# Decoder layer: the last token of a tile taken apart, 16-bit integers for rounding, the convolution's bias in silu, and copies moved to ScalarE and GpSimd

### What does this kernel compute?

```python
def act_quant(x):                  # one scale per token, over the whole width
    scale = 127.0 / clip(max(abs(x), -1), 1e-05)
    return clip(round(x * scale), -128, 127) / scale
def weight_quant(w):               # one scale per matrix
    scale = 1.0 / clip(mean(abs(w)), 1e-05)
    return clip(round(w * scale), -1, 1) / scale
# x: 512 tokens x 256 on each core, in three residual steps
q, k, v = layernorm(x) @ Wq, layernorm(x) @ Wk, layernorm(x) @ Wv      # 16 heads of 16
A = tril((q * 16**-0.5) @ k.T) ** 2                                    # each head, causal
x = x + ((A @ v) / (A.sum(-1) + 1e-5)) @ Wo
h = layernorm(x) @ ctx.T                                               # ctx: 512 x 256
x = x + (gelu(h) * h) @ ctx
h = act_quant(layernorm(x)) @ weight_quant(w1).T                       # 512 x 1024
h = silu(conv3(h, conv_w) + conv_b)                                    # 3 taps along the tokens, each channel alone
x = x + act_quant(h) @ weight_quant(w2).T
```

### Which lines change?

Four things are changed, and the order of the calls on every engine with them.

- Edge tokens: the last token of tiles 0, 1 and 2 (`EDGES` = 3) no longer belongs to its tile. The tiles are finished with 127 rows (`inner`), as soon as their own window is convolved. The three edge tokens get a maximum, scale, down product and store of their own at the end. `x2` of them is fetched by three small transfers. Each tile's store is two transfers, of rows 0 to 111 and of the rest.
- Rounding: the product with the scale is written as int16 (`xq_whole`, `hidden_whole`), then copied to bf16. The weights are scaled into int16 and clipped in one pass.
- Bias: the bias matmuls and all that prepared them go; silu adds the bias of each block of 128 channels, and so is called once per block instead of once per two blocks (32 calls instead of 16). The swapped taps are copied on the chip instead of loaded.
- Engines: ScalarE does the bf16 copies of tiles 0 to 2 and scales their down products; GpSimd adds `x2` to them, and computes the per-token factors `sdq3` and `sdq4`.

`BY_PEAKS` is empty, so `hidden_peaks`, `token_max` and `peaks_transpose` of the full diff are never called.

```diff
...
-    UP_STEPS, DOWN_STEPS = 5, 3
+    UP_STEPS, DOWN_STEPS = 4, 2
+    BY_PEAKS = ()
+    EDGES = T - 1
+    SPREAD = 112
+    HALF_ROWS = [(t, h) for t in range(T) for h in range(2)]
+    BY_SCALAR = ((0, 0), (0, 1), (1, 0), (1, 1), (2, 0), (2, 1))
+    BY_VECTOR = [x for x in HALF_ROWS if x not in BY_SCALAR]
...
+        def inner(t):
+            return P if t == T - 1 else P - 1
...
-            sp.dma_start(cw_swapped[0:Q, :, :], conv_w[Q:P]).then_inc(conv_loaded, 16)
-            sp.dma_start(cw_swapped[Q:P, :, :], conv_w[0:Q]).then_inc(conv_loaded, 16)
...
+            for t in range(EDGES):
+                sp.wait_ge(x2_ready, t + 1)
+                sp.dma_start(edge_x2[t:t + 1, :], x2[P - 1:P, t, :]).then_inc(edge_x2_loaded, 16)
             for t in range(T):
-                sp.wait_ge(out_ready, t + 1)
-                sp.dma_start(rows(out, t, 1), y[:, t:t + 1, :]).then_inc(rows_stored, 16)
-            sp.wait_ge(rows_stored, 16 * T)
+                sp.wait_ge(out_ready[t], 1)
+                if t == T - 1:
+                    sp.wait_ge(edge_out_ready, 1)
+                    sp.dma_start(out[P - 1:L - P:P, :], edge_y[:, :]).then_inc(rows_stored, 16)
+                for a, e in ((0, SPREAD), (SPREAD, inner(t))):
+                    sp.dma_start(out[t * P + a:t * P + e, :], y[a:e, t, :]).then_inc(rows_stored, 16)
+            sp.wait_ge(rows_stored, 16 * (2 * T + 1))
...
+            def add_down(t):
+                n = inner(t)
+                pool.wait_ge(down_scaled[t], 1)
+                pool.tensor_tensor(y[0:n, t, :], down_rows[0:n, t, :], x2[0:n, t, :], ALU.add).then_inc(out_ready[t], 1)
+            def undo_of_edges():
+                pool.wait_ge(edge_clipped_ready, 1)
+                pool.wait_ge(mean_ready[1], 1)
+                pool.tensor_scalar(edge_undo[:, :], edge_clipped[:, :], wmean[0:EDGES, 1:2], 1.0 / 127.0, ALU.mult,
+                                  ALU.mult).then_inc(edge_undo_ready, 1)
...
-                raw = w_raw[:, w * KD * F:(w + 1) * KD * F]
-                act.activation(raw, raw, ACT.Identity, scale=wscale[:, w:w + 1],
-                               bias=magic[:, 0:1]).then_inc((quantise_up, quantise_down)[w], 1)
+                act.activation(w_whole[w], w_raw[:, w * KD * F:(w + 1) * KD * F], ACT.Copy,
+                               scale=wscale[:, w:w + 1]).then_inc((quantise_up, quantise_down)[w], 1)
             def round_rows(t):
                 act.wait_ge(row_scale_ready, t + 1)
-                act.activation(xn3[:, t, :], xn3[:, t, :], ACT.Identity, scale=rsc3[:, t:t + 1],
-                               bias=magic[:, 0:1]).then_inc(row_rounded, 1)
+                act.activation(xq_whole[:, t, :], xn3[:, t, :], ACT.Copy, scale=rsc3[:, t:t + 1])\
+                    .then_inc(row_rounded, 1)
...
             def silu(w, c, b, bank):
                 a, e = WINDOW[w]
                 act.wait_ge(conv_in_psum, CONVOLVED.index((w, c)) + 1)
-                if (w, c, b) == (0, 0, 0):
-                    act.wait_ge(quantise_up, UP_STEPS)
-                    act.wait_ge(quantise_down, DOWN_STEPS)
+                if w == 0 and b == 0:
+                    act.wait_ge((quantise_up, quantise_down)[c], 1)
+                    if c == 0:
+                        act.wait_ge(conv_loaded, 32)
                 fs = bank_blocks(w, c, b)
-                act.activation(act_out[:, fs[0]:fs[-1] + 1:2, a:e], bank_view(bank, w, c, b),
-                               ACT.Silu).then_inc(silu_ready, 1)
+                for n, f in enumerate(fs):
+                    ins = act.activation(act_out[:, f, a:e], bank_view(bank, w, c, b)[:, n, :], ACT.Silu,
+                                         bias=cb[:, f:f + 1])
+                ins.then_inc(silu_ready, 1)
+            def round_hidden(t, h):
+                a, e = t * P, t * P + inner(t)
+                act.wait_ge(hidden_scaled, 2 * t + h + 1)
+                act.activation(hq[:, 4 * h:4 * h + 4, a:e], hidden_whole[:, 4 * h:4 * h + 4, a:e],
+                               ACT.Copy).then_inc(hq_ready_by_scalar, 1)
+            def scale_down(t, bank):
+                n = inner(t)
+                act.wait_ge(down_in_psum, t + 1)
+                act.wait_ge(token_undo_ready, t + 1)
+                act.activation(down_rows[0:n, t, :], psum[0:n, bank, 0:D], ACT.Copy,
+                               scale=sdq4[0:n, t:t + 1]).then_inc(down_scaled[t], 1)
+            def load_silu_table():
+                act.activation(table_probe[:, :], ones[:, 0:1], ACT.Silu)
...
+            load_silu_table()
+            silu(0, 0, 0, 4)
+            silu(0, 0, 1, 7)
+            round_rows(2)
+            silu(0, 1, 0, 6)
+            silu(0, 1, 1, 5)
+            silu(1, 0, 0, 7)
+            xqT_copy(2, 6)
+            silu(1, 0, 1, 4)
+            xn2T_copy(3, 7)
             gelu(3, 0, 5)
-            round_rows(1)
-            xqT_copy(0, 7)
-            gelu(3, 1, 4)
-            xqT_copy(1, 7)
-            round_rows(2)
-            silu(0, 0, 0, 6)
-            silu(0, 0, 1, 4)
-            silu(0, 1, 0, 1)
-            silu(0, 1, 1, 2)
-            silu(1, 0, 0, 6)
-            xqT_copy(2, 5)
-            silu(1, 0, 1, 7)
-            silu(1, 1, 0, 4)
-            silu(1, 1, 1, 2)
+            s2B_copy(0, 4)
+            gelu(3, 1, 6)
+            silu(1, 1, 0, 6)
+            round_hidden(0, 0)
+            round_hidden(0, 1)
             round_rows(3)
-            s2B_copy(0, 7)
+            silu(1, 1, 1, 4)
             silu(2, 0, 0, 5)
+            silu(2, 0, 1, 0)
             xqT_copy(3, 4)
-            silu(2, 0, 1, 2)
             silu(2, 1, 0, 6)
             silu(2, 1, 1, 1)
-            s2B_copy(1, 6)
+            s2B_copy(1, 1)
             silu(3, 0, 0, 4)
-            silu(3, 0, 1, 1)
+            silu(3, 0, 1, 0)
+            round_hidden(1, 0)
             silu(3, 1, 0, 7)
-            silu(3, 1, 1, 5)
-            s2B_copy(2, 6)
-            s2B_copy(3, 6)
+            silu(3, 1, 1, 6)
+            s2B_copy(2, 5)
+            round_hidden(1, 1)
+            scale_down(0, 0)
+            round_hidden(2, 0)
+            scale_down(1, 6)
+            s2B_copy(3, 5)
+            round_hidden(2, 1)
+            edge_scales_copy(6)
+            scale_down(2, 5)
...
-            def cap_weights(w):
-                sem_w, dst = ((quantise_up, w_part),
-                              (quantise_down, w_dn_q[:, :, :].rearrange("p f n -> p (f n)")))[w]
-                dve.wait_ge(sem_w, 1)
-                dve.tensor_scalar(dst, w_raw[:, w * KD * F:(w + 1) * KD * F], MAGIC + 1.0, -MAGIC, ALU.min,
-                                  ALU.add).then_inc(sem_w, 1)
-            def floor_up():
-                src = w_part.rearrange("p (k g e h c) -> p k g e h c", k=KD, e=2, h=2, c=Q)
+                dve.tensor_scalar(w_whole[w], w_raw[:, w * KD * F:(w + 1) * KD * F], wscale[:, w:w + 1], None,
+                                  ALU.mult).then_inc((quantise_up, quantise_down)[w], 1)
+            def clip_up():
+                src = w_whole[0].rearrange("p (k g e h c) -> p k g e h c", k=KD, e=2, h=2, c=Q)
                 dst = w_up_q[:, :, :].rearrange("p k (g e h c) -> p k g e h c", e=2, h=2, c=Q)
-                dve.wait_ge(quantise_up, 2)
+                dve.wait_ge(quantise_up, 1)
                 dve.tensor_scalar(dst[:, :, :, 0, :, :].rearrange("p k g h c -> p (k g) (h c)"),
                                   src[:, :, :, 0, :, :].rearrange("p k g h c -> p (k g) (h c)"),
-                                  -1.0, None, ALU.max).then_inc(quantise_up, 1)
+                                  1.0, -1.0, ALU.min, ALU.max).then_inc(quantise_up, 1)
                 for h in range(2):
                     dve.tensor_scalar(dst[:, :, :, 1, 1 - h, :].rearrange("p k g c -> p (k g) c"),
                                       src[:, :, :, 1, h, :].rearrange("p k g c -> p (k g) c"),
-                                      -1.0, None, ALU.max).then_inc(quantise_up, 1)
-            def floor_down():
-                dve.wait_ge(quantise_down, 2)
-                flat = w_dn_q[:, :, :].rearrange("p f n -> p (f n)")
-                dve.tensor_scalar(flat, flat, -1.0, None, ALU.max).then_inc(quantise_down, 1)
+                                      1.0, -1.0, ALU.min, ALU.max).then_inc(quantise_up, 1)
+            def clip_down():
+                dve.wait_ge(quantise_down, 1)
+                dve.tensor_scalar(w_dn_q[:, :, :].rearrange("p f n -> p (f n)"), w_whole[1], 1.0, -1.0,
+                                  ALU.min, ALU.max).then_inc(quantise_down, 1)
...
-                dve.tensor_scalar(xq[:, t, :], xn3[:, t, :], -MAGIC, None, ALU.add).then_inc(xq_ready, 1)
+                dve.tensor_copy(xq[:, t, :], xq_whole[:, t, :]).then_inc(xq_ready, 1)
...
+            def swap_taps():
+                dve.wait_ge(conv_loaded, 32)
+                for b in range(2):
```

(224 more changed lines are left out.)

510 lines of the change are left out of this document (230 added, 280 removed).

### What did one profiled run look like?

The page is one execution under the profiler, slowest core; times in us unless marked ns, Lnnn a source line. Parts: engine busy times, 40 slices in busy tenths (PEclk is TensorE's granted clock), DMA queues, the critical chain, the costliest instruction groups (busy, mean ns, idle before and its releaser), DMA issues.

```text
span 94.8 us, 3151 instructions; the slowest of 8 cores (93.3 to 94.8 us)
## 1 busy us (share of the span) xinstructions
PE 88.0 (93%) x1345; PEld 74.9 (79%) x1345; DVE 55.9 (59%) x152; ACT 49.3 (52%) x93; POOL 26.0 (27%) x61
## 2 busy tenths in 40 slices
PE   4978999999799999999999999999999999997870
PEld 4958877798587787887889988988899889895540
DVE  1165739030034510279406999999951979999990
ACT  2424485786585997966991514273728061321100
POOL 6747270049896209103002042240200000000000
PEclk9999999999999999999999999999999999999999
DMA  1989997960000000000000000000000000001004
GB/s 33 230 144 276 319 353 188 251 207 17 0 3 0 0 7 0 0 7 7 0 7 0 0 0 0 0 0 7 7 0 7 0 7 0 7 0 51 4 3 166
DMA packets 4798, 5.47 MB, mean 58 GB/s; under 512 B 688, under 2 KB 4272, under 8 KB 4784
## 3 DMA queue, kind: packets, MB, share of 16 engines
q1 hardware_dynamic: 4240, 4.75, 16.9%
q10 hardware_dynamic: 544, 0.52, 2.8%
HBM read 4.75 MB, written 0.52 MB: 56 GB/s over the span
## 4 chain that ended last, share of the span: by engine, by line
PE 63%; SPq 11%; DMA 9%; DVE 7%; POOL 4%; issue 2%; DVEq 0%
PE psum L924 18%; PE psum L1101 11%; DMA cb<-conv_b 9%; PE psum L995 8%; PE psum L1042 7%; PE psum L975 7%; POOL A L269 3%; SPq L236 3%; PE psum L1110 3%; DVE act_out L751 3%; PE psum L929 2%; SPq L239 2%; PE psum L1004 2%; PE psum L1092 2%; DVE mx L730 1%
## 5 line engine op out<-in xcount | busy, mean ns | idle before, releaser
L395 ACT ACTIVATE A<-psum 128x1024 f32<-128x1024 f32 x20 | 19.5, 1025 | 5.6 <-PE psum L975 5.6
L258 POOL TENSOR_TENSOR rs<-mv,neg_half 128x1 f32<-128x1 f32 x12 | 6.7, 558 | 31.4 <-DVE mv L593 31.4
L1101 PE MATMUL psum<-hs,diags 64*64 64x128 f32 (+2 forms) x384 | 11.8, 268 | 0.0
L975 PE MATMUL psum<-qT,kT 32*128 32x256 f32 x160 | 11.5, 399 | 0.0
L1101 PEld LDWEIGHTS psum<-hs,diags 64*64 64x64 f32 x384 | 10.4, 133 | 0.0
L995 PE MATMUL psum<-A,V 128*32 128x128 f32 x320 | 9.9, 274 | 0.5 <-POOL A L269 0.5
L995 PEld LDWEIGHTS psum<-A,V 128*32 128x32 f32 x320 | 8.5, 110 | 2.0 <-POOL A L269 1.1
L269 POOL TENSOR_SCALAR_AFFINE_SELECT A<-A 128x1024 f32<-128x1024 f32 x8 | 8.7, 1094 | 3.2 <-ACT A L395 3.2
L975 PEld LDWEIGHTS psum<-qT,kT 32*128 32x128 f32 x160 | 7.5, 184 | 2.1 <-issue 1.1
L935 PE MATMUL psum<-ones 128*128 128x128 f32 x36 | 7.1, 365 | 2.0 <-POOL ones L320 1.2
L924 PE MATMUL psum<-xn2T,ctxT 128*128 128x128 f32 x64 | 8.7, 278 | 0.0
(11 more groups left out here) (110 smaller groups left out, 155.5 us busy)
## 6 DMA issues: line engine op xcount, KB each, us to landing
act_out<-w_up SPq DMA_DIRECT2D x1, 1024.0 KB, 11.3
act_out<-w_down SPq DMA_DIRECT2D x1, 1024.0 KB, 10.3
wqk_raw<-w_qk ACTq DMA_DIRECT2D x2, 256.0 KB, 4.9
ctxT<-ctx_cols SPq DMA_DIRECT2D x1, 512.0 KB, 11.2
ctxR<-ctx_rows SPq DMA_DIRECT2D x1, 512.0 KB, 12.6
out<-xn SPq DMA_DIRECT2D x4, 128.0 KB, 1.9
x_in<-x SPq DMA_DIRECT2D x2, 128.0 KB, 3.9
x_in<-x SPq DMA_DIRECT2D x1, 256.0 KB, 7.4
```

Source lines behind the costliest of these rows:

```text
L258: pool.tensor_tensor(rs[n][:, t:t + 1], mv[n][:, t, 1:2], neg_half[:, t:t + 1], ALU.pow).then_inc(rstd_ready[n], 1)
L395: act.activation(A[:, c % RING, 2 * h:2 * h + 2, :, :, :].rearrange("p r m e n -> p (r m e n)"), psum[:, 2 * h:2 * h + 2, :].rearrange("p ...
L975: ins = pe.matmul(psum[:, r, m * 2 * P:(m + 1) * 2 * P], kT[row:row + ROWS, j, m, :], qT[row:row + ROWS, t, m, :, :].rearrange("p e t -> p ...
L1101: ins = pe.matmul(bank_view(bank, w, c, b)[col:col + Q, n, :], diags[row:row + Q, f, tap, :], hs[row:row + Q, f, a + tap:e + tap], start=F ...
```

### What were the times without the change?

| | |
|---|---|
| median of 3 runs | 97.79 us (97.64 to 109.5) |
| the profiled execution | 96.65 us |
| its span, slowest core (core 1) | 94.8 us |
| spans of the eight cores | 93.3 to 94.8 us |
| mean granted TensorE clock, core 1 | 0.998 |
| busy: PE, DVE, ACT, POOL | 88.0, 55.9, 49.3, 26.0 us |
| DVE busy in 50 to 60, 60 to 70 us | 9.10, 9.53 us |
| DVE busy in 70 to 78, 78 to 86, 86 to 95 us | 4.63, 7.67, 6.42 us |
| PE busy in 78 to 86, 86 to 95 us | 8.00, 4.83 us |
| ACT busy in 60 to 70, 70 to 78, 78 to 86 us | 5.23, 3.90, 2.05 us |
| DMA read and written on core 1 | 4.75 and 0.52 MB |
| chain that ended last, share of the span | PE 63%, SPq 11%, DMA 9%, DVE 7%, POOL 4% |

### Did it help?

Run time went up by 3.6%.

The changed kernel took 101.09 us, against 97.43 to 97.79 us for the kernel before on the same chip: a ratio of 1.0357, 95% interval 1.0312 to 1.0402, so 3.6% slower. Every ratio here leaves out runs in which two or more cores hold a granted clock of about 0.81 from some 12 us to the end, and runs over 1.5% above the fastest of the same kernel. Two runs of the changed kernel remain, of 101.09 and 101.11 us. In the first the eight spans were 95.5, 95.3, 94.0, 96.1, 94.9, 99.4, 96.1 and 94.3 us, and the mean granted clock of the core with 99.4 us was 0.966. In the second the slowest core took 99.4 us as well, at 0.981, and another 97.0 us at 1.000. The time of the changed kernel is the slowest span and 1.7 us.

A forecast was written before the change was run, and what follows sets the result against it. The chain of waits was taken to run almost only through TensorE to about 83 us, and through VectorE from 84.58 us up to the finishes. Sum: 97.8 - 1.7 - 0.5 - 2.0 + 0.8 = 94.4 us, range 92.2 to 97.0.

The forecast's parts named there:

- the one on the first 20 us: Opening: the chain waits until 20.18 us for the bias transfer; masks first and two transfers fewer gain 0.5 us.
- Eight bias matmuls less in each convolution call: TensorE, eight convolution calls: at most 0.24 us a call on the chain, up to 1.9 us; 1.7 us taken.
- The tail: VectorE from 84.58 to 92.42 us: two finishes and two rounding passes leave, edge tokens add; 2.0 us net gain.
- the edge tokens: Tail: their small operations add about 1 us, already counted in the net gain of 2.0 us.
- Three transfers behind the last finish: End of the kernel: three transfers issued instead of one, 0.42 us each, adding 0.8 us.
- int16 costs no more than float32 in the passes on VectorE: VectorE passes: one that writes int16 lasts as long as one that writes float32.
- The named rival: ScalarE, feed-forward step: 2.6 us of table loads and 1.5 us of queueing hold up convolutions, 98.5 us; chance of slower 0.07.

### Why was the prediction wrong?

The prediction was 94.4 us, faster by 3.4 us; the time was 101.09 us (101.11 in a second run), a ratio of 1.0357. The main cause is the opening. VectorE now takes the statistics of tile 1 before it normalises tile 0, and TensorE transposes both tiles before it projects any, with half the filler matmuls between (they compute nothing and keep TensorE busy). So everything waits for the second transfer of `x`; TensorE is idle, and on some cores it runs at half speed for some three microseconds or more. The slowest of eight cores sets the time. The late norm alone, put into the old kernel, took 100.08 us against 96.64 (ratio 1.034). The changed kernel with its whole old opening came to a ratio of 1.007. With more filler alone it came to 1.013, at a clock that no longer fell; with the first norm alone put back, to 1.022.

- The step that failed is the one on the first 20 us: that the new order of masks and diagonals, with fewer transfers, would gain 0.5 us. The masks did lose their wait for the bias (the first attention sums start at 17.48 us instead of 21.95 on core 1), but TensorE had other work, and the reordered first norm and transposes, which the sum did not look at, turned the term into a loss of about 2.9% of the time. The order lists of VectorE and TensorE in the full diff showed it: a wait for the second transfer in front of the first product.
- The sum was made for one core. The kernel before has spans of 93.3 to 94.8 us; the changed one had 94.0 to 99.4 and 93.3 to 99.4 us in its two timed runs, while its best profiled core, at 93.8 us, was as fast as ever. What differs between cores is when `x` arrives: the statistics of tile 1, which wait for its second transfer, began at 4.98 us on one core of the changed kernel and at 7.55 us on another.
- Eight bias matmuls less in each convolution call, forecast at -1.7 us: the calls became 1.1 us shorter in all. It was given back with the old opening restored, where the rest of the change shows alone: TensorE idles 0.9 us more and does two transposes of 0.45 us more before the last convolution, and the stretch from the first projection to there grew from 74.08 to 75.36 us (0.5 us of this is not accounted for).
- The tail, forecast at -2.0 us: -0.56 us from the last convolution to the last VectorE instruction. The finishes and copies did leave VectorE, but beside GpSimd's additions its product took 1.37 us for 0.67, all on the chain, and its cast 0.70 for 0.29, little of it on the chain. And the edge tokens, forecast at about 1 us of small operations, take 1.7 us of the chain: their down product on TensorE alone took 1.04 us for three rows.
- Three transfers behind the last finish, forecast at +0.8 us: +0.1 us (2.71 against 2.60 us from the last VectorE instruction to the end).
- That int16 costs no more than float32 in the passes on VectorE held: the product took 0.68 us over 508 columns, where it had taken 0.68 to 0.69 over 512.
- The named rival, table loads and more silus on ScalarE: the mechanism occurred and was harmless. Two more loads of 1,283 ns ran, and silu grew from 5.5 to 9.3 us busy, but with the old opening the waits put down to ScalarE's silus were 0.2 us of TensorE's time between 12 and 83 us, on every core. The loss came from a part of the diff that the rival didn't name either.

One thing stays open: how the 99.4 us of the two timed runs divide between the late start and the slow passes, as those executions have no trace. The nearest trace, a core of 98.4 us in a later run of the same kernel, has both: the first projection 2.8 us later than on the core of 94.4 us (10.18 against 7.41), and 32 passes in 5.63 us instead of 3.74.

### What carries over to other kernels?

Read the first instructions of a reordered list as closely as the last: ask of each which transfer it now stands behind, and what TensorE does meanwhile. Where eight cores load at once and the slowest counts, a wait for a transfer is priced by its latest arrival, not by that of the profiled core. An engine off the path is not free help: VectorE's instructions beside an addition on GpSimd took 1.37 us for 0.67 and 0.70 for 0.29. And count cores, not only medians: with the late norm in the old kernel 11 of 32 cores had a mean clock of 0.982 or less, with the norm where it was none of 52.

### What did the runs show of the hardware?

- TensorE's clock fell after short gaps early in the program: on the core with gaps of 1.90 and 0.27 us, with 0.84 us of work in 6 to 8 us, it was 0.50 in 8 to 10 us; with gaps of 1.01 and 0.47 us in the kernel before it stayed at 1.00. The gaps alone do not decide it: in thirteen later runs of the kernel before 9 of 104 cores had a mean clock of 0.982.
- TensorE began slow on every core. Of the 56 cores in the seven profiled executions each ran 6 or 7 filler passes in 2 to 3 us and 7 in 3 to 4 us, while the record gave 1.00. With more filler the same passes ran at 12 in a microsecond from 6 us on (core 6). The Trainium skill, "TensorE: Matmul & The Clock Gate", section "What's actually happening", says that throttled is the default and activity releases it; these passes agree, and that more filler held the clock agrees as well.
- So the granted clock can read 1.00 where the matmuls run at half speed. The core of 98.3 us of the old kernel with the late norm did not lose its speed: by these windows it did not have it before 14 us. In 10 to 13 us its eight projection passes took 1.91 us instead of 1.06:

```profile
2.00:4.00 2.00, 2.00 (x11) 1.00 0.57 94
4.00:6.00 2.00, 2.00 (x11) 1.00 0.92 165
...
10.00:12.00 2.00, 1.91 (x9) 1.00 0.98 315
12.00:14.00 2.00, 2.00 (x11) 1.00 0.97 333
14.00:16.00 2.00, 2.00 (x22) 1.00 0.99 230
```

The number of instructions tells it: 11, 9 and 11 in two microseconds, and then 22. The core of 98.4 us of the changed kernel shows the same, with 6 or 7 passes in each microsecond in which it was busy throughout, until 14 us. So durations are to be read beside the clock.

- ScalarE needed 385 ns on average for a silu over 127 to 129 columns of PSUM with a bias of its own for each partition, and 389 ns for one over 256 without.
- A down product for three rows took TensorE 1.03 us, and one for 127 rows 1.04 us (eight passes of 256 columns each).
